# Embedding product of a language-model tower in three rounded products, with the query bias moved to ScalarE

### Which function is being tuned?

```python
h = sum_i where(mask_i, take(emb_i, idx_i) @ proj_i.T, 0)      # widths 256, 64, 16, 4 -> 256
k, q, v = split(layernorm(h) @ W_kqv + b_kqv, 3)
attn = softmax(q @ k.T / sqrt(16) + slopes * (j - i), causal)
h = h + (attn @ v) @ W_proj + b_proj
h = h + experts(layernorm(h))                                   # top 8 of 32, capacity 256
```

### What was edited?

The transposed embedding is rounded to fp32r by ScalarE (hi), and VectorE subtracts it from PSUM for the rest (lo); the projection is split once in the setup. The product becomes hi·hi + hi·lo + lo·hi. Queries go to bank 1, ahead of ytok and values on TensorE, and ScalarE adds their bias. On VectorE `eps1` moves ahead of `values`; on GpSimd the fourth table's gather goes behind the power.

```diff
-        embT = sb("embT", [P, 2, (KC + 1) * P])
+        embT_hi = sb("embT_hi", [P, 2, KC + 1, P], fp32r)
+        embT_lo = sb("embT_lo", [P, 2, KC + 1, P], fp32r)
...
-        q_ps = bank[0][:, KC * S:2 * KC * S].rearrange("p (c s) -> p c s", c=KC)
+        q_ps = bank[1][:, KC * S:2 * KC * S].rearrange("p (c s) -> p c s", c=KC)
...
 # GpSimd, step
                 if has(3):
-                    gather(1 - par)
+                    gather(1 - par, range(3))
                 if has(2):
                     b, p = i + 2, par
                     wait(pool, var1_ready, b + 1)
                     nc.gpsimd.tensor_tensor(rs1[:, p, :], ve1[:, p, :], minus_half[:], ALU.pow).then_inc(rs1_ready, 1)
+                if has(3):
+                    gather(1 - par, range(3, 4))
...
 # ScalarE, step
                     wait(act, embT_done, b + 1)
-                    nc.scalar.copy(embT[:, p, 0:KC * P], embT_ps[:, 0:KC * P])
-                    nc.scalar.copy(embT[0:ER, p, KC * P:], embT_ps[0:ER, KC * P:(KC + 1) * P]).then_inc(embT_copied, 1)
+                    nc.scalar.copy(embT_hi[:, p, 0:KC, :], embT_ps[:, 0:KC * P].rearrange("p (c s) -> p c s", c=KC))
+                    nc.scalar.copy(embT_hi[0:ER, p, KC, :], embT_ps[0:ER, KC * P:(KC + 1) * P]).then_inc(embT_rounded, 1)
...
                     exps(i, par, 1)
+                if has(1):
+                    b, p = i + 1, 1 - par
+                    wait(act, q_done, b + 1)
+                    wait(act, score_done, NC * (b - 1))
+                    for r in range(KC):
+                        last = nc.scalar.activation(qT[:, p, r, :], q_ps[:, r, :], ACT.Identity, bias=qbias[:, r:r + 1])
+                    last.then_inc(qT_ready, 1)
+                if has(0):
                     exps(i, par, 2)
...
 # VectorE
-            v.tensor_copy(projT[:], bank[0][:].rearrange("p (c n) -> p c n", c=KC))
-            v.tensor_copy(projT_r[:], bank[1][0:ER, 0:DM]).then_inc(proj_ready, 1)
+            v.tensor_copy(projT_hi[:, 0:KC, :], bank[0][:].rearrange("p (c n) -> p c n", c=KC))
+            link(v.tensor_copy(projT_hi[0:ER, KC, :], bank[1][0:ER, 0:DM]))
+            v.tensor_tensor(projT_lo[:, 0:KC, :], bank[0][:].rearrange("p (c n) -> p c n", c=KC), projT_hi[:, 0:KC, :],
+                            ALU.subtract)
+            v.tensor_tensor(projT_lo[0:ER, KC, :], bank[1][0:ER, 0:DM], projT_hi[0:ER, KC, :], ALU.subtract
+                            ).then_inc(proj_ready, 1)
...
+            def embed_rest(b, p):
+                wait(dve, embT_rounded, b + 1)
+                v.tensor_tensor(embT_lo[:, p, 0:KC, :], embT_ps[:, 0:KC * P].rearrange("p (c s) -> p c s", c=KC),
+                                embT_hi[:, p, 0:KC, :], ALU.subtract)
+                v.tensor_tensor(embT_lo[0:ER, p, KC, :], embT_ps[0:ER, KC * P:(KC + 1) * P], embT_hi[0:ER, p, KC, :],
+                                ALU.subtract).then_inc(embT_copied, 1)
...
-            def queries(b, p):
-                v.tensor_tensor(qT[:, p, :, :], q_ps, qbias[:].unsqueeze(2).to_broadcast([P, KC, S]),
-                                ALU.add).then_inc(qk_ready, 1)
...
                 if has(-4):
                     count(i - 4, same, t(-4))
+                if has(2):
+                    embed_rest(i + 2, same)
                 if has(0):
                     minima(i, same, 0)
...
                     denominators(i - 1, other)
+                if has(2):
+                    eps1(i + 2, same)
                 if has(1):
                     values(i + 1, other)
...
                 if has(-3):
                     chosen(i - 3, other)
-                if has(2):
-                    eps1(i + 2, same)
...
                     weight_sum(i - 3, other)
-                if has(1):
-                    queries(i + 1, other)
...
 # TensorE
             def scores(i, p):
-                wait(pe, qk_ready, i + 1)
+                wait(pe, kT_ready, i + 1)
+                wait(pe, qT_ready, i + 1)
...
                     wait(pe, h_copied, upto(i + 3))
+                    wait(pe, qT_ready, upto(i + 2))
...
             def queries(b, p):
-                project_T(q_ps, wq, b, p).then_inc(qk_done, 1)
+                wait(pe, h_copied, upto(b + 2))
+                wait(pe, score_read, NC * (b - 1) + 2)
+                project_T(q_ps, wq, b, p).then_inc(q_done, 1)
...
             def hidden(b, p):
+                wait(pe, embT_rounded, b + 1)
+                wait(pe, score_read, NC * (b - 2) + 2)
+                tiles = [(slice(0, P), c) for c in range(KC)] + [(slice(0, ER), KC)]
+                for n, w in enumerate((projT_hi, projT_lo)):
+                    for rows, c in tiles:
+                        mm(h_ps, embT_hi[rows, p, c, :], w[rows, c, :], start=(n == 0 and c == 0), stop=False)
                 wait(pe, embT_copied, b + 1)
-                wait(pe, score_read, NC * (b - 2) + 2)
-                for c in range(KC):
-                    mm(h_ps, embT[:, p, c * P:(c + 1) * P], projT[:, c, :], start=(c == 0), stop=False)
-                mm(h_ps, embT[0:ER, p, KC * P:(KC + 1) * P], projT_r[:], start=False, stop=True).then_inc(h_done, 1)
+                for rows, c in tiles:
+                    last = mm(h_ps, embT_lo[rows, p, c, :], projT_hi[rows, c, :], start=False, stop=(c == KC))
+                last.then_inc(h_done, 1)
...
                     keys(i + 1, other)
+                if has(1):
+                    queries(i + 1, other)
                 if has(-1):
                     ytok(i - 1)
                 if has(1):
                     values(i + 1, other)
-                    queries(i + 1, other)
```

More of the change, by code:

```diff
@@ L109, in bass_lm_tower_kernel @@
         proj_rows = sb("proj_rows", [P, KC, EW])
-        projT = sb("projT", [P, KC, DM])
-        projT_r = sb("projT_r", [ER, DM])
+        projT_hi = sb("projT_hi", [P, KC + 1, DM], fp32r)
+        projT_lo = sb("projT_lo", [P, KC + 1, DM], fp32r)
         gate_rows = sb("gate_rows", [NE, DM])
@@ L243, in bass_lm_tower_kernel @@
         embT_done = sem("embT_done")
+        embT_rounded = sem("embT_rounded")
         embT_copied = sem("embT_copied")
@@ L254, in bass_lm_tower_kernel @@
         ln1T_copied = sem("ln1T_copied")
-        qk_done = sem("qk_done")
-        qk_ready = sem("qk_ready")
+        k_done = sem("k_done")
+        q_done = sem("q_done")
+        kT_ready = sem("kT_ready")
+        qT_ready = sem("qT_ready")
         v_done = sem("v_done")
@@ L451, in prepare_gather, with gather @@
                 wait(pool, idx_copied, b + 1)
-            def gather(p):
-                for n in range(4):
+            def gather(p, tables):
+                for n in tables:
                     nc.gpsimd.indirect_dma_start(
@@ L766, in keys @@
             def keys(b, p):
-                wait(dve, qk_done, b + 1)
+                wait(dve, k_done, b + 1)
                 wait(dve, score_done, NC * (b - 1))
@@ L771, in keys @@
                 v.scalar_tensor_tensor(kT[:, p, :, 1, :], k_ps, odd[:],
-                                       kbias_odd[:].unsqueeze(2).to_broadcast([P, KC, S]), ALU.mult, ALU.add)
-            def queries(b, p):
-                v.tensor_tensor(qT[:, p, :, :], q_ps, qbias[:].unsqueeze(2).to_broadcast([P, KC, S]),
-                                ALU.add).then_inc(qk_ready, 1)
+                                       kbias_odd[:].unsqueeze(2).to_broadcast([P, KC, S]), ALU.mult, ALU.add
+                                       ).then_inc(kT_ready, 1)
             def residual(b, p, t):
@@ L1091, in keys @@
                 wait(pe, score_read, NC * (b - 1) + 1)
-                project_T(k_ps, wkqv, b, p)
+                project_T(k_ps, wkqv, b, p).then_inc(k_done, 1)
             def queries(b, p):
-                project_T(q_ps, wq, b, p).then_inc(qk_done, 1)
+                wait(pe, h_copied, upto(b + 2))
+                wait(pe, score_read, NC * (b - 1) + 2)
+                project_T(q_ps, wq, b, p).then_inc(q_done, 1)
             def values(b, p):
```

### Where does the old version spend its time?

The page is one execution under the profiler, slowest core; times in us unless marked ns, Lnnn a source line. Parts: engine busy times, 40 slices in busy tenths (PEclk is TensorE's granted clock), DMA queues, the critical chain, the costliest instruction groups (busy, mean ns, idle before and its releaser), DMA issues.

```text
span 644.0 us, 16973 instructions
## 1 busy us (share of the span) xinstructions
PE 576.1 (89%) x5132; PEld 503.0 (78%) x5132; DVE 484.4 (75%) x1686; ACT 412.3 (64%) x1187; POOL 377.2 (59%) x430
## 2 busy tenths in 40 slices
PE   5699999999999999999999986389999899898880
PEld 4688888888888888888878864279998888787770
DVE  6168899999999999999989995657767676675530
ACT  0158888888888888888878874145554555455440
POOL 5654465564656565564556211328777787778774
PEclk9799999999999999999999998569999999999996
DMA  4300000101010100101010001328878787888843
GB/s 107 109 3 10 27 21 23 35 19 36 19 36 19 36 19 19 36 19 36 18 35 21 29 28 37 102 81 178 191 178 170 169 183 164 183 170 176 175 73 43
DMA packets 54463, 48.84 MB, mean 76 GB/s; under 512 B 13848, under 2 KB 52123, under 8 KB 54429
## 3 DMA queue, kind: packets, MB, share of 16 engines
q0 software_dynamic: 16896, 18.07, 17.2%
q1 hardware_dynamic: 37532, 30.35, 16.0%
HBM read 35.60 MB, written 17.86 MB: 83 GB/s over the span
## 4 chain that ended last, share of the span: by engine, by line
POOL 22%; issue 16%; PE 9%; ACT 2%; DMA 2%; DVE 1%; POOLq 1%; DVEq 0%; ACTq 0%
POOL out_dram L515 11%; POOL xg L505 9%; DMA out_dram<-eo,rows_all 2%; PE bank L1059 1%; ACT sc L533 1%; PE bank L1085 1%; POOL emb L456 1%; PE bank L1067 1%; PE bank L1040 1%; PE bank L1128 1%; PE bank L1116 1%; PE bank L1029 1%; PE bank L1101 1%; ACT pT L540 0%; PE bank L1134 0%
## 5 line engine op out<-in xcount | busy, mean ns | idle before, releaser
L533 ACT ACTIVATE sc<-sc,mn 128x128 f32<-128x128 f32 x512 | 160.2, 394 | 1.7 <-DVE mn L712 1.7
L456 POOL DMA_INDIRECT emb<-in_L_tok_emb_dram,idx x128 | 134.4, 1050 | 39.0 <-issue 35.6
L515 POOL DMA_INDIRECT out_dram<-eo,rows_all x64 | 102.9, 1607 | 43.6 <-DMA out_dram<-eo,rows_all 17.8
L540 ACT COPY pT<-bank 128x512 f32<-128x512 f32 x128 | 74.7, 584 | 30.5 <-PE bank L1059 28.8
L706 DVE TENSOR_TENSOR sc<-bank,bias_neg 128x512 f32<-128x512 f32 x128 | 83.7, 673 | 13.0 <-PE bank L1040 11.0
L465 POOL TENSOR_TENSOR rs<-ve,minus_half 128x1 f32<-128x1 f32 x32 | 17.5, 547 | 120.9 <-DVE ve L719 120.9
L712 DVE TENSOR_REDUCE mn<-sc 128x4 f32<-128x512 f32 x128 | 83.2, 668 | 0.0
L505 POOL DMA_INDIRECT xg<-xrow,rows_all x64 | 63.5, 992 | 31.6 <-issue 18.9
L1059 PE MATMUL bank<-ident,sc 128*128 128x128 f32 x512 | 73.3, 276 | 0.6 <-ACT sc L533 0.5
L620 ACT ACTIVATE eo<-bank,wcol 128x256 f32<-128x256 f32 x64 | 26.9, 471 | 66.7 <-DMA out_dram<-eo,rows_all 53.9
L1059 PEld LDWEIGHTS bank<-ident,sc 128*128 128x128 f32 x512 | 57.3, 141 | 11.5 <-issue 10.3
(11 more groups left out here) (165 smaller groups left out, 1486.8 us busy)
## 6 DMA issues: line engine op xcount, KB each, us to landing
gu<-_L_ffn_gate_up_proj_dram SPq DMA_DIRECT2D x32, 256.0 KB
dn<-in_L_ffn_down_proj_dram SPq DMA_DIRECT2D x32, 192.0 KB, 3.7
xrow<-xr SPq DMA_DIRECT2D x32, 144.0 KB, 1.8
gu<-_L_ffn_gate_up_proj_dram SPq DMA_DIRECT2D x64, 64.0 KB
out_dram<-h SPq DMA_DIRECT2D x32, 128.0 KB, 1.8
emb<-in_L_tok_emb_dram,idx POOLq DMA_INDIRECT x128, 2.3
xg<-xrow,rows_all POOLq DMA_INDIRECT x64, 3.0
out_dram<-eo,rows_all POOLq DMA_INDIRECT x64, 4.5
```

The lines of the kernel that those rows point to most:

```text
L456: nc.gpsimd.indirect_dma_start(out=emb[:, p, STARTS[n]:STARTS[n] + WIDTHS[n]], out_offset=None, in_=EMBS[n], in_offset=bass.IndirectOffset ...
L515: nc.gpsimd.indirect_dma_start(out=out, out_offset=bass.IndirectOffsetOnAxis(ap=rows_all[:, e, c:c + 1], axis=0), in_=eo[:, p, c, :], in_o ...
L533: last = nc.scalar.activation(sc[:, p, c, j, :], sc[:, p, c, j, :], ACT.Exp, bias=mn[:, p, c, j:j + 1], scale=-1.0)
L540: nc.scalar.copy(pT[:, c, :, :], probT_ps[c][:].rearrange("p (j s) -> p j s", j=HC)).then_inc(probT_copied, 1)
```

### What were the times without the change?

| What | Value |
|---|---|
| Time, median of 3 runs | 643.47 us (643.04 to 646.87) |
| Profiled execution: its own time / its span | 645.84 us / 644.0 us |
| Busy shares over the span | PE 89%, PEld 78%, DVE 75%, ACT 64%, POOL 59% |
| Busy in the batch loop, 200 to 340 us (140 us) | PE 139.02, PEld 119.16, DVE 127.06, ACT 116.63, POOL 78.93 |
| Granted TensorE clock there, in shares of full speed | 1.00 |
| Score products (L1040) of two batches in a row start at | 200.79 and 211.94 us |
| ScalarE's idle time in that round | 0.91, 0.52 and 0.20 us, each until a PE product |
| VectorE's query bias (L775) | 0.41 us a batch |

### What happened to the run time?

Slower: a run takes 0.8% more time than it did.

| | Before | After |
|---|---|---|
| Median of 20 runs | 642.78 us | 647.5 us |
| Ratio, with its 95% interval | | 1.008 (1.0062 to 1.0099) |
| Span of the profiled execution | 644.0 us | 645.3 us |
| Score products, first start to last start | 35.80 to 379.15: 343.35 us | 34.10 to 382.63: 348.53 us |
| One round in the rolled part of the loop | 11.15, 11.15 us | 11.21, 11.39 us in turn |

The kernel is 0.8% slower, about 5 us, where some 16 us had been forecast. In the profiled executions the batch loop alone is 5.2 us longer: 3.2 us in 27 steady rounds (301.04 us before, 304.26 after), and 2.0 us in four rounds at its edges, the first two, the one that leaves the rolled loop, and the last (42.31 and 44.27 us).

A forecast was written before the change was run, and what follows sets the result against it. The prediction took a tight ring of four engines, not one full engine, to bound the batch loop. About 0.5 us per batch over some 30 batches made 15 us, plus 1 us in the setup: 659 us, range 645 to 668.

The forecast's parts named there:

- a longer ScalarE chain: Batch loop: the copy of yT would end 0.9 us later, less 0.2 and 0.2 us: about 0.5 us per batch.
- The product saves little, 0.1 us.: Embedding product on TensorE: from 1.19 us to nine rounded products at 0.12 us, 1.08 us; 0.1 us saved per batch.
- The subtraction takes 0.6 us, of which 0.4 passes on, and the query bias 0.5 us.: VectorE ahead of the first minimum: 0.6 us, 0.4 delaying exponentials; ScalarE's two query-bias activations: 0.6 us, 0.5 with overlap.
- 0.2 us of waiting on ScalarE and 0.2 us ahead of the output's weights: Around the copy of yT: room of 0.2 and 0.2 us, cutting its 0.9 us delay to about 0.5 us per batch.
- Queries wait for the copy of h, about in time: Queries share h's bank and wait for its copy; values and divided y come later, still about in time; no size.
- A ring of four engines: Batch loop, 11.15 us per batch: scores, VectorE's sums and minima, ScalarE's exponentials and copies, yT copy, output product, next scores.
- TensorE alone: Rival: added work falls into ScalarE's and VectorE's idle time; about 640 us; chances faster 0.10, same 0.17.
- 1 us in the setup: Setup, ahead of the batch loop: 1 us more, on top of 15 us over some 30 batches.

### Why was the prediction right in its direction and wrong in its size?

The forecast was 659 us, 0.5 us more per batch, from a longer ScalarE chain. The kernel took 647.5 us, a ratio of 1.008 (1.0062 to 1.0099). A round, from the first score product of one batch to that of the next, took 11.21 and 11.39 us in turn, 11.30 us on average instead of 11.15: 0.15 us more per batch. With slower rounds at its edges the loop was 5.2 us longer.

**The main cause.** VectorE subtracts the rounded embedding from the full one ahead of its first minimum, 0.53 us from start to start. With that subtraction alone left out (the product then lacks lo·hi), and all else of the change kept, the ratio was 1.0004 (0.9987 to 1.002) and every round 11.16 us. It sits at the head of two rings, chains of waits that both come back to TensorE. One goes through the first exponentials, the copy of h (the projected embedding) and the queries, which now share h's bank; the subtraction delays it in every other round. The other goes through the second minimum, the exponentials, the query bias and the copy of yT (the transposed attention result) to the output product. With the subtraction in place, another bank for the queries alone gave 1.0097 (1.0063 to 1.013), and the query bias back on VectorE alone 1.0065 (1.0033 to 1.0097): each shortens one of two rings of the same length. Both at once gave 0.9996 (0.9973 to 1.0018).

The shared bank is the second cost; it eats up what TensorE saves. Without the subtraction the queries' weights still load 5.71 us after the scores, behind the copy of h. With the queries also in another bank than h they load at 5.47 us, the round is 10.93 us, and the ratio is 0.9901 (0.9874 to 0.9929). So from 11.15 us TensorE saved 0.22, the shared bank took 0.23 back, and the subtraction added 0.14 on average.

Point by point:

- *The product saves little, 0.1 us.* Right as far as it went: it fell from 1.19 to 1.06 us. With the waits gone the round lost 0.22 us: keys and queries, each 0.99 to 1.00 us from start to next start before, took 0.89 to 0.90 us there, while the transposes behind the values took 0.32 to 0.33 instead of 0.22 us. The prediction had no term for these.
- *The subtraction takes 0.6 us, of which 0.4 passes on, and the query bias 0.5 us.* Right: 0.53 us (204.67 to 205.20) and 0.50 us (208.87 to 209.37), start to start. In the short rounds ScalarE came to `ex`, the exponentials of the routing, 0.89 us later against the scores (8.79 instead of 7.90 us), where 0.9 was forecast; in the long ones 1.03 us later.
- *Of these 0.9 us, 0.2 us of waiting on ScalarE and 0.2 us ahead of the output's weights take off 0.4.* This step failed; the room on ScalarE is the mis-sized term. These are the rows before, ahead of the copy of yT:

```profile
208.69 0.32 ACT L573 ACTIVATE ex<-logits,nmax 128x32 f32<-128x32 f32 x1
...
209.20 0.37 ACT L577 COPY ln2T<-bank 128x256 f32<-128x256 f32 x1 [0.20 <-PE bank L1029]
```

From `ex` at 208.69 to the copy of yT at 210.30 it was 1.61 us; after the change 0.94 us (210.54 to 211.48), with the same instructions between. So 0.67 us of room was there (0.64 us by the same reckoning in the long round). The profile marked 0.20 us of it as a wait, and 0.14 us were two gaps of 0.07 us that no row marks. The remaining 0.33 us was hidden, because a ScalarE instruction lasts longer than it holds up the next: after the change a 0.35 us copy (at 210.75) was followed 0.25 us later by the next (at 211.00). The copy of yT ended 0.22 us later against the scores (10.10 us instead of 9.88), not 0.7. Ahead of the output's weights 0.15 us went, as 0.05 of the 0.20 us stayed. With these sizes the forecast's own sum comes out: 0.89 - 0.67 - 0.15 = 0.07 us for the short round and 1.03 - 0.64 - 0.15 = 0.24 us for the long one, where 0.06 and 0.24 us were measured. The path was right, then, and its room too small. "Perfetto Trace Analysis" in the Trainium skill, section "Optimizing Scalar/DVE Operations", says that the fixed access overhead of a ScalarE or VectorE instruction shows about doubled in its profiled latency, since the half that acknowledges the write overlaps the next instruction; here the direction agrees, with 0.35 us shown and 0.25 us held.
- *Queries wait for the copy of h, about in time.* The forecast gave this wait no cost. Wrong: TensorE's weight loads (PEld) stood idle for 0.18 or 0.36 us per round before the queries, and from keys to queries it was 1.16 or 1.34 us, instead of 0.90 us without a wait. Ending that wait alone won nothing, but with the subtraction also gone it was worth 0.23 us per round (11.16 to 10.93). "PSUM — Partial Sum Buffer" in the Trainium skill, section "PSUM bank collisions raise a hardware error", says that two engines may not use one bank in the same partitions at once, even at different columns, which is why the shared bank needs the wait. No run here leaves the wait out while the bank is shared.
- *A ring of four engines, and not TensorE alone, sets the round.* Wrong for the kernel before, where TensorE's weight loads followed one on the other around the loop, but for five gaps of 0.15 to 0.33 us that the profile puts on no other engine. ScalarE waited for it: the copy of yT began at 210.30, 0.04 us behind the transposes that it reads (209.88 + 0.38 us). Once the two new waits were away, all of TensorE's own 0.22 us came through.
- *1 us in the setup.* Not seen: the first scores start at 34.10 us, and at 35.80 before.

Every other round was 0.18 us longer, which no term had. The loop body holds two batches. In the first, VectorE's first bias sum starts 1.57 us after the scores, in the second 1.39 us. That was so before too (1.56 and 1.39), but the first minimum had room then (in the late case it ended at 215.69 us, 0.37 us ahead of the exponentials): ScalarE's first exponentials started 4.12 us after the scores in both. With the subtraction ahead they start at 4.14 and 4.32 us, each 0.03 us behind the end of the minimum (205.86 and 217.25 us). These are the two rows of the first batch before, whose scores start at 211.94:

```profile
213.50 0.69 DVE L706 TENSOR_TENSOR sc<-bank,bias_neg 128x512 f32<-128x512 f32 x1 [0.36 <-PE bank L1040]
...
216.06 1.28 ACT L533 ACTIVATE sc<-sc,mn 128x128 f32<-128x128 f32 x4
```

What stays open: whether the subtraction elsewhere, behind the first minimum or on another engine, keeps the 1% was not tried. No run undoes the earlier queries on TensorE, the earlier `eps1` on VectorE or the later fourth gather on GpSimd, so what each of them is worth isn't known; with all three kept, the fastest kernel here took 0.9901 of the time before. With the full fp32 product put back and the rest of the change kept, the round was 11.16 us as well, yet the ratio was 1.0045 (1.0023 to 1.0067). With the subtraction alone left out, on another chip, the loop was as long (345.04 against 344.90 us) and the ratio 1.0004. So some 0.4% between such ratios arises outside the loop or from chip to chip and isn't explained; nor is why the rounds at the loop's edges grew by 2.0 us.

### What carries over to other kernels?

Measure the room on a chain from start to start against the tightest spacing that the same instructions show elsewhere; the waits that a profile shows are only part of it. Where two rings through one engine have come to the same length, undoing either one alone shows nothing (here 1.0097 and 1.0065), so undo them together before calling either harmless, and look for the instruction that both share. Work that saves time on the pacing engine pays only if its helper doesn't stand at the head of the chain that feeds that engine.

### What did the runs show of the hardware?

- The first VectorE instruction of the rolled loop's body starts 0.17 to 0.18 us later against the scores than the same one in the body's second half (1.56 and 1.57 against 1.39 us). That it is the loop's jump was not tested; in the unrolled rounds around 80 us the rounds don't alternate (11.20 and 11.19 us).
- The normalisation that writes xr takes 0.41 us in every round before, and 0.62 us in the long rounds after, where it starts 0.47 us behind the start of a gather on GpSimd (220.10 and 219.63 us). In the short rounds it starts 0.32 us behind one (208.61 and 208.29) and takes 0.42 us. Which of the two engines held the other wasn't tested.
- With weights of 128x128 and 256 columns, rounded products followed each other every 0.12 us in both stages; three of them per tile came to 1.06 us where the full fp32 product took 1.19 us.
